# Graph layer with radial filters on one core: an unrolled node stage, and square-root steps on another engine

### What is the reference?

```python
h   = relu(layernorm(x))                                   # node stage
hn  = h @ node_w + node_b                                  # node stage, then gathered by edge
r   = exp(-0.5 * ((d - centers) / widths)**2) * env(d)     # edge stage, 64 bases
W   = silu(silu(mlp_rbf(r) @ filt_w1 + b1) @ filt_w2 + b2) @ filt_w3 + b3
agg = segment_sum(hn[dst] * W, src)                        # scatter with add
f   = layernorm(h + agg) * ln_g + ln_b                     # final stage
out = x + f * sigmoid(f @ gate_w + gate_b)
```

### Which lines change?

The loop of the node stage is unrolled on every engine. Six slots hold x, and h is written over it in place, so x is loaded up to four groups ahead; the stores of hn move from ScalarE's queue to SyncE's, and the last one goes out in three parts. TensorE, ScalarE and VectorE wait bank by bank and not for a whole group. One bias product serves two column blocks of a bank; the third bank's bias is added by VectorE, which also takes that bank's product. In the node stage and the final stage alike the Newton steps and the shift run on GpSimd (14 instructions for each group or batch), and VectorE does three for the seed. All clears are issued by SyncE, four groups during the stage and six after the last store of hn. The envelope, the first distances and the small weights are done earlier.

```diff
+            def root(base, n, at, done):                      # GpSimd, both norms
+                v, h, r = v_all[:, at], yy[:, 0:n], f_rstd[:, at]
+                y = [y_all[:, at], newton[0][:, 0:n], newton[1][:, 0:n], r]
+                for k in range(3):
+                    step = base + 4 * k
+                    if k:
+                        pool.wait_ge(root_step, step)
+                    G.tensor_tensor(h, y[k], y[k], ALU.mult).then_inc(root_step, 1)
+                    pool.wait_ge(root_step, step + 1)
+                    G.tensor_tensor(h, h, v, ALU.mult).then_inc(root_step, 1)
+                    pool.wait_ge(root_step, step + 2)
+                    G.tensor_scalar(h, h, -0.5, 1.5, ALU.mult, ALU.add).then_inc(root_step, 1)
+                    pool.wait_ge(root_step, step + 3)
+                    G.tensor_tensor(y[k + 1], h, y[k], ALU.mult).then_inc(root_step, 1)
+                pool.wait_ge(root_step, base + 12)
+                G.tensor_tensor(h, f_mv[:, at, 0], r, ALU.mult).then_inc(root_step, 1)
+                pool.wait_ge(root_step, base + 13)
+                G.tensor_scalar(f_shift[:, at], h, -1.0, None, ALU.mult).then_inc(done, 1)
...
+            for g in range(N_GROUPS):                         # SyncE, node stage
+                sp.wait_ge(h_ready, G_T * (g + 1))
+                sp.dma_start(agg_v[0][g], xh[g % X_SLOTS]).then_inc(h_out[g % X_SLOTS], 16)
+                if g >= 2:
+                    store_hn(g - 2)
+                    if g + 4 < N_GROUPS:
+                        load_x(g + 4)
+                if g in range(2, 2 + N_EARLY):
+                    clear(g - 2)
...
+            store_hn(N_GROUPS - 2)
+            store_last_hn()
+            for s in range(2, 4):
+                distances(s, s % 2)
+            for g in range(N_EARLY, N_GROUPS):
+                clear(g)
...
-            for g in range(N_EARLY, N_GROUPS):                # GpSimd, after 16 gathers
-                clear(g)
...
+            def node_products(g):                             # TensorE
+                for b, bank in enumerate((z3[0], z3[1], wps[0])):
+                    pe.wait_ge(hT_ready, 3 * g + b + 1)
+                    if b < 2:
+                        wait_past(pe, hnA_ready, 2 * (g - 1) + b + 1)
+                        both = bias_parts[:, 1:2, :].to_broadcast([96, 2, HID])
+                        nc.tensor.matmul(bank[:].rearrange("p (a n) -> p a n", a=2), ones_bf[:], both, start=True, stop=False)
+                    else:
+                        wait_past(pe, hnV_ready, g)
...
+            def f_root(b):                                    # GpSimd, final stage
+                members = BATCHES[b]
+                at = slice(members[0] * G_T, (members[-1] + 1) * G_T)
+                pool.wait_ge(seed_step, 3 * (N_GROUPS + b + 1))
...
+                root((N_GROUPS + b) * ROOT_STEPS, len(members) * G_T, at, fnrm_ready)
```

More of the change, by code:

```diff
@@ L156, in groups @@
             return [t[:, at + i * G_LEN:at + (i + 1) * G_LEN].rearrange("p (t h) -> p t h", t=G_T) for i in range(first, first + n)]
-        xg = groups(x_sb, 0)
+        X_SLOTS = 6
+        xh = groups(own, 0) + groups(x_sb, 0)
         hT = groups(work, 0)
         og = groups(work, SLOTS)
-        hg = groups(own, 0)
         zeros = groups(own, SLOTS, 1)[0]
@@ L180, in build @@
         st6 = sb("st6", [P, 2 * G_T, 6])
-        st2 = [sb(f"st2{i}", [P, G_T, 2]) for i in range(SLOTS)]
-        var_e = sb("var_e", [P, 2 * G_T])
+        v_all = sb("v_all", [P, N_GROUPS * G_T])
+        y_all = sb("y_all", [P, N_GROUPS * G_T])
         seed = sb("seed", [P, 2 * G_T], I32)
@@ L188, in build @@
         f_shift = sb("f_shift", [P, N_GROUPS * G_T])
-        rstd = [sb(f"rstd{i}", [P, G_T]) for i in range(SLOTS)]
-        shift = [sb(f"shift{i}", [P, G_T]) for i in range(SLOTS)]
+        nb_bc = sb("nb_bc", [P, HID])
         src_r = [src_r_all[:, i * SUPER:(i + 1) * SUPER] for i in range(2)]
@@ L220, in build @@
         sp_pass = sem("sp_pass")
-        ve_pass = sem("ve_pass")
         p_const = sem("p_const")
-        x_in = [sem(f"x_in{i}") for i in range(SLOTS)]
+        x_in = [sem(f"x_in{i}") for i in range(X_SLOTS)]
+        nb_in = sem("nb_in")
         hn_free = [sem(f"hn_free{i}") for i in range(SLOTS)]
-        h_out = [sem(f"h_out{i}") for i in range(SLOTS)]
+        h_out = [sem(f"h_out{i}") for i in range(X_SLOTS)]
+        hn_last = sem("hn_last")
         zeroed = sem("zeroed")
@@ L294, in build @@
         N_WTS = 18
-        SLOT_USES = [len(range(i, N_GROUPS, SLOTS)) for i in range(SLOTS)]
-        LN_STEPS = 14
+        HN_USES = [len(range(i, N_GROUPS - 1, SLOTS)) for i in range(SLOTS)]
+        H_USES = [len(range(i, N_GROUPS, X_SLOTS)) for i in range(X_SLOTS)]
         BATCHES = ((0,), (1,), (2, 3), (4, 5), (6, 7), (8, 9))
         BATCH_OF = [b for b, members in enumerate(BATCHES) for g in members]
-        F_STEPS = 14
+        ROOT_STEPS = 13
         x_v = x.rearrange("(g p t) h -> g p t h", p=P, t=G_T)
@@ L316, in wait_past @@
                 engine.wait_ge(semaphore, n)
[L318 to L326, removed]
         def yT_banks(g):
             return ((z1, z2[0]), (wps[1], cps[0]))[g % 2]
-        def before(n, slot, d):
-            return n + (slot - d) // SLOTS, (slot - d) % SLOTS
         def edge_loop(eng, step, extra):
@@ L398, in distances, with load_x @@
                     distances_half(s, q, half)
[L400 to L408, removed]
+            def load_x(g):
+                slot = g % X_SLOTS
+                if g >= X_SLOTS:
+                    sp.wait_ge(t_ready, 3 * (g - X_SLOTS + 1))
+                    sp.wait_ge(h_out[slot], 16)
+                sp.dma_start(xh[slot], x_v[g]).then_inc(x_in[slot], 16)
@@ new lines, in _, with clear, store_hn @@
+            N_EARLY = 4
+            def clear(g):
+                if g == 0:
+                    sp.wait_ge(p_step, 4)
+                    for a in agg:
+                        sp.dma_start(a[DUMP:T_ROWS, :], zeros[:, 0, :]).then_inc(zeroed, 16)
+                for a in agg_v[1:]:
+                    sp.dma_start(a[g], zeros).then_inc(zeroed, 16)
+            def store_hn(g):
+                sp.wait_ge(hnA_ready, 2 * (g + 1))
+                sp.wait_ge(hnV_ready, g + 1)
+                sp.dma_start(hn_v[g], og[g % SLOTS]).then_inc(hn_free[g % SLOTS], 16)
@@ new lines, in store_last_hn @@
+            def store_last_hn():
+                g = N_GROUPS - 1
+                for b in range(3):
+                    if b < 2:
+                        sp.wait_ge(hnA_ready, 2 * g + b + 1)
+                    else:
+                        sp.wait_ge(hnV_ready, g + 1)
+                    part = slice(2 * b, min(2 * b + 2, G_T))
+                    sp.dma_start(hn_v[g][:, part, :], og[g % SLOTS][:, part, :]).then_inc(hn_last, 16)
+            load_x(0)
+            load_x(1)
+            load_x(2)
@@ new lines, in _ @@
+            sp.dma_start(dist_c, dist.rearrange("(p c) -> p c", p=P)).then_inc(dist_in, 16)
+            load_x(3)
+            weights()
+            load_x(4)
+            load_x(5)
+            for g in range(N_GROUPS):
[7 more added lines that the diff above has]
+                    clear(g - 2)
+                if g == 5:
+                    sp.wait_ge(env_ok, 1)
+                    sp.dma_start(env_d.rearrange("(p c) -> p c", p=P), ev[0]).then_inc(env_out, 16)
+                if g == 6:
+                    sp.wait_ge(env_out, 16)
+                    for s in range(2):
+                        distances(s, s)
+                if g == 8:
@@ L445, in two @@
                     src_half(n * 2 + j // 2, j // 2, j % 2)
[L447 to L450, removed]
+            sp.wait_ge(t_ready, 3 * N_GROUPS)
             sp.wait_ge(zeroed, 16 * (N_TAB + (N_TAB - 1) * N_GROUPS))
-            for i in range(SLOTS):
-                sp.wait_ge(h_out[i], 16 * SLOT_USES[i])
+            for i in range(X_SLOTS):
+                sp.wait_ge(h_out[i], 16 * H_USES[i])
             for n in range(N_AHEAD):
@@ L492, in _ @@
                                base=0, pattern=[[-1, P]], channel_multiplier=1).then_inc(p_const, 1)
[L493 to L504, removed]
-                clear(g)
+            G = nc.gpsimd
+            def root(base, n, at, done):
[16 more added lines that the diff above has]
+                G.tensor_scalar(f_shift[:, at], h, -1.0, None, ALU.mult).then_inc(done, 1)
+            for g in range(N_GROUPS):
+                pool.wait_ge(seed_step, 3 * (g + 1))
+                wait_past(pool, nrm_ready, g)
+                root(g * ROOT_STEPS, G_T, slice(g * G_T, (g + 1) * G_T), nrm_ready)
             for i in range(SLOTS):
-                pool.wait_ge(hn_free[i], 16 * (SLOT_USES[i] + 1))
+                pool.wait_ge(hn_free[i], 16 * HN_USES[i])
+            pool.wait_ge(hn_last, 48)
             def gather(s, n, q, j):
@@ L525, in scatter @@
```

(153 more changed lines are left out.)

85 lines of the change are left out of this document (26 added, 59 removed).

### What does the profiler show before the change?

How to read it: one execution, slowest core, us unless ns; L and a number is a source line. 1 busy time by engine, 2 the same in 40 slices (tenths; PEclk the granted TensorE clock), 3 DMA queues, 4 the chain that set the end, 5 groups by cost and what they waited for, 6 DMA issues and landing times.

```text
span 2745.1 us, 44269 instructions
## 1 busy us (share of the span) xinstructions
PE 2273.4 (83%) x11396; PEld 1778.6 (65%) x11396; DVE 1763.3 (64%) x4489; ACT 1637.6 (60%) x2694; POOL 2042.1 (74%) x1600
## 2 busy tenths in 40 slices
PE   5888878888888888888888888888888888888737
PEld 4666666666766766666666666666666676676624
DVE  5566766666666666666666666666666666666556
ACT  5766656656656666565565565565565565565436
POOL 0278888888888888888888888888888888888720
PEclk9988888888888888888888888888888888888868
DMA  7877666666666666666666666666666666666563
GB/s 250 240 145 133 133 135 133 136 133 130 127 124 121 124 124 123 121 126 123 121 124 124 124 121 125 123 122 122 125 123 122 124 124 123 122 126 115 96 178 144
DMA packets 258492, 364.44 MB, mean 133 GB/s; under 512 B 66208, under 2 KB 173664, under 8 KB 258464
## 3 DMA queue, kind: packets, MB, share of 16 engines
q0 software_dynamic: 153360, 218.34, 47.0%
q1 hardware_dynamic: 103168, 138.77, 17.5%
q10 hardware_dynamic: 1936, 7.01, 0.6%
HBM read 234.32 MB, written 129.64 MB: 133 GB/s over the span
## 4 chain that ended last, share of the span: by engine, by line
issue 38%; POOL 30%; PE 13%; DMA 10%; ACT 4%; DVE 3%; POOLq 1%; SPq 1%; ACTq 0%; DVEq 0%
POOL agg L531 17%; POOL work L511 13%; DMA agg<-work,target 7%; PE z3a L826 3%; PE z L778 2%; PE z3b L826 2%; PE z2a L791 1%; ACT L594 1%; PE z2b L791 1%; DMA x_sb<-x 1%; ACT work L661 1%; ACT work L594 1%; DMA work<-env_d 1%; POOLq L316 1%; PE cps L814 1%
## 5 line engine op out<-in xcount | busy, mean ns | idle before, releaser
L531 POOL DMA_INDIRECT agg<-work,target x784 | 1244.8, 1588 | 247.1 <-issue 229.9
L511 POOL DMA_INDIRECT work<-hn_tab,dst_c x784 | 783.3, 999 | 314.1 <-issue 233.1
L791 PE MATMUL z2a<-a_p,w_p 64*128 64x512 f32 x588 | 244.9, 534 | 349.7 <-DVE a_p L1032 346.1
L826 PE MATMUL z3a<-a_p,f_p 128*128 128x512 f32 x1176 | 485.5, 562 | 0.0
L826 PEld LDWEIGHTS z3a<-a_p,f_p 128*128 128x128 f32 x1176 | 290.5, 254 | 189.5 <-issue 133.1
L1019 DVE TENSOR_TENSOR target<-is_dup,src_c 128x8 int32<-128x8 f32 x98 | 16.4, 168 | 594.8 <-DMA agg<-work,target 594.7
L791 PEld LDWEIGHTS z2a<-a_p,w_p 64*128 64x128 f32 x588 | 121.8, 238 | 397.3 <-DVE a_p L1032 365.9
L843 PE MATMUL wa<-f_p,a_p 128*128 128x256 f32 x2352 | 353.3, 296 | 0.0
L843 PE MATMUL wb<-f_p,a_p 128*128 128x256 f32 x2352 | 351.7, 295 | 0.0
L644 ACT ACTIVATE a_p<-z2a,b_sb 128x512 fp32r<-128x512 f32 x196 | 135.0, 689 | 362.9 <-PE z2a L791 362.4
L826 PE MATMUL z3b<-a_p,f_p 128*128 128x512 f32 x1176 | 314.9, 404 | 0.0
(11 more groups left out here) (168 smaller groups left out, 4036.0 us busy)
## 6 DMA issues: line engine op xcount, KB each, us to landing
src_r_all<-src_rows SPq DMA_DIRECT2D x196, 256.0 KB, 4.1
work<-dist SPq DMA_DIRECT2D x196, 128.0 KB
work<-env_d SPq DMA_DIRECT2D x196, 128.0 KB
work<-agg SPq DMA_DIRECT2D x20, 640.0 KB, 5.2
work<-hn_tab,dst_c POOLq DMA_INDIRECT x784, 3.7
agg<-work,target POOLq DMA_INDIRECT x784
x_sb<-x SPq DMA_DIRECT2D x10, 640.0 KB, 6.1
agg<-own SPq DMA_DIRECT2D x10, 640.0 KB, 4.6
```

The lines of the kernel that those rows point to most:

```text
L511: pool.indirect_dma_start(out=hn_g[q][j // 2][:, (j % 2) * HID:(j % 2 + 1) * HID], out_offset=None, in_=hn_tab, in_offset=bass.IndirectOff ...
L531: pool.indirect_dma_start(out=agg[i], out_offset=bass.IndirectOffsetOnAxis(ap=target[q][:, j:j + 1], axis=0), in_=summed[q][j // 2][:, (j ...
L791: i = nc.tensor.matmul(z2[m][:], w23_p[wi][part, m * P:(m + 1) * P], a1_p[q][ai][part, :], start=term == 0, stop=term == 2)
L826: i = nc.tensor.matmul(z3[m][:], f2_p[wi][:, kk, m * P:(m + 1) * P], a2_p[c1][ai][:, kk, :], start=kk + term == 0, stop=kk + term == 3)
```

### How fast was the old version?

| what | value |
|---|---|
| profiled execution, time and span | 2746.97 us, span 2745.1 us |
| busy: PE, VectorE, ScalarE, GpSimd | 83%, 64%, 60%, 74% |
| chain that ended last | issue 38%, GpSimd 30%, PE 13%, DMA 10% |
| scatters, GpSimd L531, 784 | 1244.8 us busy, mean 1588 ns |
| gathers, GpSimd L511, 784 | 783.3 us busy, mean 999 ns |
| node stage (0 to 106 us), PE idle before the transposes L743 | 29.5 us, ended by ScalarE's h |
| node stage, VectorE idle before the statistics L919 | 26.0 us, ended by the loads of x |
| node stage, ScalarE idle before L603 | 19.8 us, ended by VectorE's shift |
| GpSimd's memset and affine select on 128x128, early | 0.20 us and 0.29 us each |
| first read of the tables in the final stage | issued at 2637.49 us |

### Did it help?

Change in run time: +0.86%.

The changed kernel took 2769.9 us (median of four, 2769.27 to 2770.4) against 2746.6 us before: ratio 1.0086, 95% interval 1.0069 to 1.0104. It is 23 us slower. The profiled execution took 2769.41 us, its span is 2767.6 us.

A forecast was written before the change was run, and what follows sets the result against it. The prediction took GpSimd's gathers and scatters to bound the kernel from the first scatter on. Its sum was 2747 - 25 (earlier first scatter) + 7 (longer final stage) = 2729 us, with a range of 2716 to 2743.

The forecast's parts named there:

- What bounds the edge stage: Edge stage: GpSimd's gather (999 ns), scatter (1588 ns) and issue make 3.2 us, 784 times, left alone by the change.
- The first scatter 25 us sooner: Start to first scatter: it starts near 118 us, not 143.22; the edge stage carries the 25 us gain unchanged.
- PE's own 6 us for a group: Node stage: PE's work sets the pace; last product at 83 us against about 99, first gather at 88.
- The fill of the pipeline: Before the first scatter: 33 us of fill behind the first silu, at about 85 us, put the scatter near 118.
- The gap for the clears closes: Before the first scatter: late clears go out while gathers run, so the 15.5 us gap closes.
- The final stage pays 7 us: Final stage: the root on GpSimd costs 1.5 to 2 us more for each of four or five batches, 7 in all.
- The way to the other side: Both norm stages: GpSimd steps of about 0.8 us cancel the 25 us gain; 2787 us; slower by over 0.2%: 0.07.

### Why was the prediction wrong?

The main cause of the measured outcome is the move of the Newton steps to GpSimd. With the steps of both norm stages back on VectorE and all else of the change kept, the kernel took 2730.3 us: the move costs 38 to 40 us, and the rest of the change gains 14.6 us on the kernel before (ratio 0.9945). The measured 23 us slower is the two together. By stretches of the profile, undoing the move gives back 11.8 us up to the first scatter, 10.1 us in the edge stage and 16.2 us in the final stage.

**What bounds the edge stage.** It was said that GpSimd's gathers and scatters set the pace, so that the change can act only by when the first scatter starts and by the final stage. In the main this held: the stretch from the first scatter to the first read of the tables took 2494.3 us before and 2498.0 us after. It was also said that the change leaves the cost of a gather and a scatter alone. It doesn't: a scatter rose from 1588 to 1601 ns on average, and a gather fell from 999 to 991 ns. Over 784 of each that is 10 us more and 6 us less, and the difference is close to the 3.7 us measured. With all roots back on VectorE the scatter took 1589 ns and the gather 991, and the stretch was 6.3 us shorter than before.

**The first scatter 25 us sooner.** This is the step that failed first. It came 2.6 us later (145.9 us, and 148.1 and 146.3 in two more kernels with the same node stage), and the first gather, expected at 88 us, came at 113.8 us, where it was at 106.4 before. The reasoning took away the waits of PE that the loads of x had caused and let PE's own 6 us for a group set the pace. It did not lay the new program out as a ring: VectorE now copies a PE bank between two norms, and the root on GpSimd takes 3.9 us and more, so PE, waiting for ScalarE, waiting for GpSimd, waiting for VectorE, waits in the end for itself. An undisturbed lap took 16.2 us for two groups, 8.1 us for each. PE idled 36.8 us before the transposes after the change, and 29.5 us before it. With the node stage's roots alone back on VectorE, VectorE's waits for PE fell from 35.8 to 16.1 us, PE's idle time to 25.1 us, and the first scatter came at 135.1 us in place of 145.9; with VectorE's copies and its small weights alone one norm later in its queue it came at 136.8 us; with both roots back, moving the copies as well gave nothing (2730.4 against 2730.3 us). So loosening the ring at either place takes back 9 to 11 us, and loosening it at both no more.

**Its size even without the long root.** With both roots back the first scatter was at 134.0 us, 9.2 us sooner than before, not 25, so 16 us of the term were never there. Eleven of them are in the node stage: the first gather was at 99.2 us where 88 had been estimated. PE still idled 25.5 us before its transposes. 12.7 of them lie ahead of the first one, a wait for the first group of x, its norm and ScalarE that no load ahead shortens, and 7.1 ahead of the second group's, whose norm now stands behind VectorE's casts of the biases, which wait for the load of node_w until 12.2 us. The fill of the pipeline was estimated well: the first sum was ready at 128.7 us, 29.5 us behind the first gather, where the forecast had 30 (118 against 88). The other 5.3 us lie between this sum and the first scatter, and are the gap of the next paragraph.

**The gap for the clears closes.** It did not, though it shrank. Between the 16th and the 17th gather 10.7 us remained after the change and 13.5 us with the roots back, against 15.5 before. SyncE sent the six late clears from 116.5 to 122.8 us, and only at 142.7 us, when all had landed, the indices behind them; they shared the DMA engines with 16 gathers. It was said that the first sums would then hold the first scatter. They were ready at 141.9 us, and the scatter started at 145.9; before the change they were ready at 134.1 us and it started at 143.2. So the clears and the indices behind them still hold the first scatter for 4.0 us (5.3 with the roots back, 9.2 before). Sooner clears could gain that much at most; it was not tried.

**The final stage pays 7 us.** The mechanism was right, and so was the statement that VectorE's freed time gives nothing back; the term was mis-sized. It paid 16.1 us. A batch on the chain went from 18.9 to 23.3 us, 4.4 us more, where 1.5 to 2 had been given. The root of 14 steps runs 4.0 us undisturbed, not 3.5, and what had been given nothing is contention, 2.4 us more in each batch: two steps of 0.20 us took 1.37 and 1.45 us beside VectorE's gate product and residual sum. When VectorE was made to wait until the root was done, the steps took 0.20 and 0.21 us and the kernel fell by 7.8 us to 2762.1 us. With the final stage's roots alone back on VectorE it took 2752.1 us.

**The way to the other side.** The prediction saw the right danger, a dependent GpSimd step that is dear, but only as a price for each step (0.8 us). The undisturbed step cost 0.28 us from start to start, close to the estimate; it lost by its place in a ring and by its neighbour. That the forecast of 2729 us is near the 2730.3 us with the roots back is chance: its terms were 25 us of gain and 7 us of cost, and those of that kernel were gains of 9.2 us at the start and 6.3 us in the edge stage, and nothing in the final stage.

### What carries over to other kernels?

Moving a short dependent chain to an idle engine pays only if nothing waits for the chain: compare its length there (here 14 steps of 0.28 us against ten of 0.20 us) with the wait that ends on it, once for each turn of the loop, and look at what the first engine does meanwhile, since the two can hold each other up, as here, where 7.8 us came back from keeping VectorE's instructions with two SBUF inputs away from GpSimd's steps. When a copy or a wait goes into another engine's queue, write down the ring of waits for one turn, and ask what stands behind the new wait. A wait that a profile puts down to an instruction long done was for something else: read in the program what the waiting instruction needs. An engine that is idle in the profile can still be the one that starts the next turn.

### What did the runs show of the hardware?

A GpSimd instruction of 0.20 us took 1.37 us when it started beside a VectorE instruction of 1.48 us with two SBUF inputs, and ended just behind it: 2687.77 + 1.37 = 2689.14 us against 2687.60 + 1.48 = 2689.08. The next one took 1.45 us beside one of 1.49.

The indirect scatters are longer in every kernel in which GpSimd runs Newton steps anywhere: on average 1600 to 1602 ns over the middle of the edge stage in the changed kernel and in the four that keep some of its roots on GpSimd, and 1589 or 1590 ns in the kernel before and in the two with all roots on VectorE. It held also where these steps come only after the last scatter (the node roots back alone: 1600 ns), so it is no after-effect of having run. Between the changed kernel and the one with all roots back it accounts for 10 us of the edge stage. The gathers took 999 or 1000 ns before the change and 989 to 992 ns in all seven kernels after it, wherever the roots ran. What causes either, the place of the code or something else of the program, stays open.
